# Decoder block on eight cores: the core's own tile in a fixed slot, value products in pairs, expert weights loaded later, and a new order of the steps

**Profiler page.** The page is one execution under the profiler, slowest core; times in us unless marked ns, Lnnn a source line. Parts: engine busy times, 40 slices in busy tenths (PEclk is TensorE's granted clock), DMA queues, the critical chain, the costliest instruction groups (busy, mean ns, idle before and its releaser), DMA issues.

```text
span 110.0 us, 3368 instructions; the slowest of 8 cores (108.7 to 110.0 us)
## 1 busy us (share of the span) xinstructions
PE 101.0 (92%) x1376; PEld 78.0 (71%) x1376; DVE 74.3 (68%) x235; ACT 61.7 (56%) x138; POOL 38.5 (35%) x77
## 2 busy tenths in 40 slices
PE   5999997797999999999999979999997879999991
PEld 3788786575768666566666748867875769897990
DVE  5975456754998999989878623176157688198831
ACT  0516754562767778799874687785562329422320
POOL 6972152440482864822440391300011392000000
PEclk9999999999999999999999999999999967999999
DMA  2646456676008974475350000000000000000000
GB/s 58 124 103 181 92 135 155 165 231 162 5 9 237 226 266 145 131 226 156 97 164 0 0 6 0 6 0 6 0 0 0 9 0 0 0 0 0 6 0 24
DMA packets 5267, 8.60 MB, mean 78 GB/s; under 512 B 1121, under 2 KB 3601, under 8 KB 5169
## 3 DMA queue, kind: packets, MB, share of 16 engines
q0 software_dynamic: 1360, 4.48, 13.6%
q1 hardware_dynamic: 3442, 3.56, 12.7%
q10 hardware_dynamic: 450, 0.35, 1.7%
HBM read 7.60 MB, written 0.66 MB: 75 GB/s over the span
## 4 chain that ended last, share of the span: by engine, by line
PE 84%; DVE 7%; issue 4%; ACT 3%; POOL 1%
PE bank L1290 7%; PE bank L1482 7%; PE bank L1065 7%; PE bank L1268 6%; PE bank L1061 6%; PE bank L1491 6%; PE bank L1374 5%; PE bank L1392 4%; PE bank L1245 4%; PE bank L1146 3%; PE bank L1349 3%; PE bank L1200 3%; PE bank L1180 2%; PE bank L1248 2%; PE bank L1154 2%
## 5 line engine op out<-in xcount | busy, mean ns | idle before, releaser
L889 DVE TENSOR_REDUCE nmax<-bank 128x1 f32<-128x384 f32 (+1 forms) x32 | 19.0, 618 | 2.0 <-PE bank L1250 2.0
L702 ACT ACTIVATE prob<-bank 128x512 f32<-128x512 f32 x28 | 16.3, 596 | 3.6 <-PE bank L1268 3.2
L576 POOL TENSOR_TENSOR rstd<-veps,neghalf 128x2 f32<-128x2 f32 (+1 forms) x8 | 5.4, 682 | 19.9 <-DVE veps L827 19.8
L873 DVE TENSOR_REDUCE nmax<-bank 128x4 f32<-128x1024 f32 (+1 forms) x8 | 7.3, 953 | 6.6 <-PE bank L1154 6.6
L750 ACT ACTIVATE prob<-bank 77x512 f32<-77x512 f32 x16 | 8.7, 593 | 3.2 <-PE bank L1378 3.2
L1268 PE MATMUL bank<-Qs,Ks 83*128 83x128 bf16 x112 | 10.5, 220 | 0.0
L571 POOL TENSOR_SCALAR_AFFINE_SELECT prob<-prob 128x512 f32<-128x512 f32 x8 | 5.1, 636 | 15.0 <-ACT prob L702 14.9
L1482 PE MATMUL bank<-xownT,mw_sb 128*128 128x128 f32 x64 | 9.4, 301 | 0.0
L1268 PEld LDWEIGHTS bank<-Qs,Ks 83*128 83x128 bf16 x112 | 7.2, 98 | 2.9 <-issue 0.8
L1290 PE MATMUL bank<-prob,Vs 128*32 128x128 f32 x224 | 9.2, 279 | 0.0
L668 ACT ACTIVATE prob<-bank 128x768 f32<-128x768 f32 x8 | 6.2, 811 | 5.1 <-PE bank L1185 5.1
(11 more groups left out here) (171 smaller groups left out, 229.0 us busy)
## 6 DMA issues: line engine op xcount, KB each, us to landing
mw_sb<-in_mw POOLq DMA_DIRECT2D x8, 512.0 KB, 4.4
Ks<-k_scr SPq DMA_DIRECT2D x4, 288.0 KB
Qs<-q_scr SPq DMA_DIRECT2D x3, 192.0 KB
late_sb<-in_late SPq DMA_DIRECT2D x1, 390.0 KB, 4.9
k_scr<-kparts SPq DMA_DIRECT2D x3, 128.0 KB, 2.7
x_sb<-in_x SPq DMA_DIRECT2D x2, 128.0 KB, 3.1
before_sb<-in_before POOLq DMA_DIRECT2D x1, 256.0 KB, 4.9
q_scr<-qparts SPq DMA_DIRECT2D x3, 64.0 KB, 3.1
```

Source lines behind the costliest of these rows:

```text
L702: act.activation(prob[n % PRB][:, i * S:(i + 1) * S], ps[k][:], ACT.Exp).then_inc(s_exp, 1)
L873: ins = dve.tensor_reduce(nmax0[n % 2][:, lt], four[:, :, cols], AX.X, ALU.max, negate=True)
L889: dve.tensor_reduce(nmax[n - NG][:, i:i + 1], ps[k][:, 0:key_blocks(n) * P], AX.X, ALU.max, negate=True)\
```

**Timings so far.**

| | us |
|---|---|
| median of three timed runs | 112.79 (112.4 to 112.95) |
| the profiled execution's own time | 111.84 |
| its span on the slowest core (core 7; the others 108.7 to 109.8) | 110.0 |
| TensorE matmul busy | 101.0 (92%) |
| VectorE busy | 74.3 (68%) |
| ScalarE busy | 61.7 (56%) |
| GpSimd busy | 38.5 (35%) |
| share of TensorE in the chain of work that ended last | 84% |

**Computes.**

```python
x = x + attn(layernorm(x), W_qkv, W_o)            # x (2, 512, 128), 16 heads of 8, causal, ALiBi
x = x + mlp(cross_attn(layernorm(x), ctx))        # 77 context rows of 96, 16 heads, MLP 128 -> 256 -> 128
# mixture of experts, 8 experts, each takes the best 128 of 512 tokens
probs = softmax(layernorm(x) @ gate_w)
top_p, top_idx = top_k(transpose(probs), 128)
y = gelu(x[top_idx] @ w1) @ w2 * top_p
x = x + scatter_add(y, top_idx)
```

**Change tried.**

- The tiles now sit in slots. The core's own tile is always slot 2; tile 0 takes the place that the own tile leaves. VectorE forms the slots from the transposed, normalised tiles with masked multiply-adds (`slots_in`), GpSimd does it for the residual (`slot_residual`, `px`) and the tie-breaking rows (`before_in_slots`, `bf`). Both slots 2 and 3 need the last tile.
- The own products of TensorE (`own_xn`), their copy, and the sums `x_pick` go.
- Value products of two groups accumulate into one bank, side by side in a 32-wide window (`v_window`), so that there is one copy, transposition and division for two groups.
- Ranking compares the first three slots as soon as they are known, and the fourth by itself. Experts begin when slot 2 is ready.
- Every expert weight load waits until the stacks have been read (`stacks_read`), `before_sb` too.
- The warm-up products fall from 30 to 24, seven idle products ahead of the second transposition go and four are put in ahead of the last MLP steps; `ORDER_TABLE` is new as a whole. GpSimd's program from the attention's end on is now `p2 0, ca 7, bf, ca 8, ca 9, mw 4, p2 1, ca 10, ca 11, mw 5, px 0, px 1, p2 2, px 2, mw 6, px 3, mw 7, p3 0`.

```diff
+def in_pairs(tile):
+
+    return tile.rearrange("p t (h w) -> p t h w", w=VW)[:, :, :, 0:2 * VROW].rearrange("p t h (b e) -> p t h b e", b=2)
...
+OWN = 2
+SLOT_TILE = {0: 1, 1: 2, 3: 3}
 M_BLOCKS = ((0, 1), (2,), (3,))
-G_BLOCKS = ((0, 1), (2,), (3,))
+P_BLOCKS = ((0, 1, 2), (3,))
+
+
+def known_after(slot):
+    return block_of(Q_BLOCKS, SLOT_TILE.get(slot, NT - 1)) + 1
 
...
-ls 0, fx, ls 1, p1 0, lx 0, p1 1, wqs, xt 0 0, fill 7 7, lx 1, hr, xc 0 0, xt 1 1, kz1 2, xc 1 1, qproj 0 3, kz 0 2,
-qproj 1 4, q0c 3, kz 1 2, kproj 0 6, qpart 0 4, kproj 1 7, kza 6, qwrite 0, qrest 0 4, mx0 0 0 1 2 3, kpart 0 0 6,
...
+xc 0 2, xt 0 2, xt 1 6, ls 0, ls 1, kproj 0 3, qproj 0 7, xc 1 6, kza 3, lx 0, q0c 7, wqs, kpart 0 0 3, fx, lx 1, dc,
+kpart 1 0 2, hr, qpart 0 0, kpart 0 1 3, kpart 1 1 2, kz 0 6, kproj 1 2, kz 1 6, qproj 1 0, kz1 6, mr0 0 4 5 6 7,
+krest 0 0 3, vc 0 1, krest 1 0 2, kpart 0 2 3, np0 0, vproj 0 1, mr0 1 0 1 2 3, krest 0 1 3, qrest 0 0, kpart 1 2 2,
...
+ra 6 5, ge 1 5, px 3, kb 7 7, wt, eo 2 1, ra 7 3, re 0 1, eo 3 1, re 1 1, ge 2 3, eh 6 2, re 2 1, mw 7, re 3 1,
+re 4 5, re 5 5, eo 4 5, p3 0, eo 5 5, re 6 6, p3 1, ge 3 6, re 7 3, p3 2, ge 4 4, ptc 1 5, eh 7 2, ge 5 3, ge 6 2,
+eo 6 6, ge 7 2, at 1, eo 7 3
 """
 ORDER = [(what, *map(int, args)) for what, *args in
...
-    HIDDEN = 3
-    WARM = 30
+    HIDDEN = 4
+    WARM = 24
...
+        y_sets = ((0, 1, 2, 3), (4, 5), (6,), (7,))
+
+        def v_window(tile, h, second):
+
+            at = VROW + VW * h - (VROW if second else 0)
+            return tile[:, at:at + VW]
+
+        def y_of(e, k):
+            i = e - y_sets[block_of(y_sets, e)][0]
+            return ps[k][:, i * C:(i + 1) * C]
 
...
+            def stacks_read():
+
+                for i in range(NG // 2):
+                    if new(s_kstack[i], 16 * HALVES):
+                        pool.wait_ge(s_kstack[i], 16 * HALVES)
+                    if new(s_qstack[i], 16 * PARTS):
+                        pool.wait_ge(s_qstack[i], 16 * PARTS)
+
+            def load_before():
+                stacks_read()
+                pool.dma_start(before_sb[:], before).then_inc(s_before, 16)
 
             def head_weights():
...
+            def before_in_slots():
+
+                pool.wait_ge(s_before, 16)
+                pool.wait_ge(s_shares, 1)
+                for slot, t in SLOT_TILE.items():
+                    pool.tensor_scalar(before_at[:, slot * P:(slot + 1) * P], before_sb[:, t * P:(t + 1) * P],
+                                       rest_sb[:, t:t + 1], tie_sb[:, t:t + 1], ALU.mult, ALU.add)
+                to = before_at[:, OWN * P:(OWN + 1) * P]
+                link(pool.tensor_scalar(to, before_sb[:, 0:P], own_sb[:, 0:1], None, ALU.mult))
+                for t in range(1, NT):
+                    link(pool.tensor_scalar(before_share[:], before_sb[:, t * P:(t + 1) * P], own_sb[:, t:t + 1], None, ALU.mult))
+                    ins = pool.tensor_tensor(to, to, before_share[:], ALU.add)
+                    if t < NT - 1:
+                        link(ins)
+                ins.then_inc(s_beforeat, 1)
+
+            def slot_residual(m):
+
+                if m == OWN:
+                    shares = [(t, own_sb[:, t:t + 1]) for t in range(NT)]
+                else:
+                    t = SLOT_TILE[m]
+                    shares = [(0, own_sb[:, t:t + 1]), (t, rest_sb[:, t:t + 1])]
+                to, onto = x_at[:, m], b2_sb
+                if new(s_late, 48):
+                    pool.wait_ge(s_late, 48)
+                if m:
+                    pool.wait_ge(s_at, m)
+                if new(s_shares, 1):
+                    pool.wait_ge(s_shares, 1)
+                for i, (t, share) in enumerate(shares):
+                    if new(s_res, block_of(Q_BLOCKS, t) + 1):
+                        pool.wait_ge(s_res, block_of(Q_BLOCKS, t) + 1)
+                    link(pool.tensor_scalar(share_of[:], x_sb[:, t], share, None, ALU.mult))
+                    ins = pool.tensor_tensor(to, onto, share_of[:], ALU.add)
+                    onto = to
+                    if i < len(shares) - 1:
+                        link(ins)
+                ins.then_inc(s_at, 1)
 
             def first_causal(n, p):
 
@@ -585,29 +668,14 @@
             def third_deviation(m):
                 deviation(M_BLOCKS[m], s_var3, s_rstd3, m + 1)
...
-            def add_bias(m):
-                tiles = Q_BLOCKS[m]
-                if new(s_late, 48):
-                    pool.wait_ge(s_late, 48)
-                pool.wait_ge(s_xn2, m + 1)
-                xb = x_sb[:, span(tiles)]
-                pool.tensor_tensor(xb, xb, b2_sb.unsqueeze(1).to_broadcast([P, len(tiles), C]), ALU.add)\
-                    .then_inc(s_b2, 1)
...
             def weights(i):
                 tile, src = ((mw1_sb, mw1), (mw2_sb, mw2))[2 * i // WEIGHT_PIECES]
                 n = 2 * E // WEIGHT_PIECES
                 at = i % (WEIGHT_PIECES // 2) * n
+                stacks_read()
                 pool.dma_start(tile[:, at:at + n], src[:, at:at + n]).then_inc(s_moew, 16)
...
-            pool.wait_ge(s_mlpres, len(M_BLOCKS))
-            for t in range(NT):
-                ins = pool.tensor_scalar(x_pick[:, t], x_sb[:, t], own_sb[:, t:t + 1], None, ALU.mult)
-            link(ins)
-            link(pool.tensor_tensor(x_pick[:, 0:2], x_pick[:, 0:2], x_pick[:, 2:4], ALU.add))
-            pool.tensor_tensor(x_own[:], x_pick[:, 0], x_pick[:, 1], ALU.add).then_inc(s_xown, 1)
...
-            def copy_oT(n, k):
-                width = W if n < NG else P
-                if new(s_pv, n + 1):
-                    act.wait_ge(s_pv, n + 1)
-                if n >= 2:
-                    if new(s_oTp, n - 1):
-                        act.wait_ge(s_oTp, n - 1)
-                act.copy(oT[n % 2][:, 0:width], ps[k][:, 0:width]).then_inc(s_oT, 1)
+            def copy_oT(u, k):
+                width = W if u < NG // 2 else P
+                if new(s_pv, 2 * u + 2):
+                    act.wait_ge(s_pv, 2 * u + 2)
+                if u >= 2:
+                    if new(s_oTp, u - 1):
+                        act.wait_ge(s_oTp, u - 1)
+                act.copy(oT[u % 2][:, 0:width], ps[k][:, 0:width]).then_inc(s_oT, 1)
 
...
+            def constants():
+                dve.wait_ge(s_ident, 1)
+                dve.tensor_copy(identb[:], ident[:])
+                dve.tensor_scalar(negidentb[:], ident[:], -1.0, None, ALU.mult).then_inc(s_identb, 1)
+                dve.tensor_reduce(headmask[:], ident[:].rearrange("p (i j d) -> p j i d", i=NG, j=G), AX.XY, ALU.add)\
+                    .then_inc(s_headmask, 1)
 
...
+            def slots_in(q, k):
+
+                def share(to, turned, part, of, onto):
+                    return dve.scalar_tensor_tensor(to, turned, part[:, of:of + 1], onto, ALU.mult, ALU.add)
+
+                dve.wait_ge(s_xnT2p, q + 1)
+                turned = {t: ps[k][:, i * P:(i + 1) * P] for i, t in enumerate(Q_BLOCKS[q])}
+                if q == 0:
+                    dve.wait_ge(s_shares, 1)
+                    link(dve.tensor_tensor(first_shares[:], turned[0].unsqueeze(1).to_broadcast([P, NT, P]),
+                                           own_sb[:].unsqueeze(2).to_broadcast([P, NT, P]), ALU.mult))
+                    share(ownT[:], turned[1], own_sb, 1, first_shares[:, 0])
+                else:
+                    dve.wait_ge(s_slotT, q)
+                    t = Q_BLOCKS[q][0]
+                    to = share(xnT[:, OWN * P:(OWN + 1) * P] if t == NT - 1 else ownT[:], turned[t], own_sb, t, ownT[:])
+                    if t == NT - 1:
+                        to.then_inc(s_slotT, 1)
+                m = [m for m, t in SLOT_TILE.items() if t in turned][0]
+                share(xnT[:, m * P:(m + 1) * P], turned[SLOT_TILE[m]], rest_sb, SLOT_TILE[m], first_shares[:, SLOT_TILE[m]])\
+                    .then_inc(s_slotT, 1)
 
             def cross_maxima(t, *to):
...
-                        ins = pe.matmul(to[VW * i:VW * i + VW, q:W], Vs[:, j, G * i + n, :],
-                                        probs[:, i // 2, i % 2, cols], start=(j == 0), stop=(j == 1),
+                        ins = pe.matmul(to[VW * i:VW * i + VW, q:W], v_window(Vs[:, j], G * i + n, not first),
+                                        probs[:, i // 2, i % 2, cols], start=(first and j == 0),
+                                        stop=(not first and j == 1),
...
-            def own_xn(m, k):
-
-                if new(s_xn3, m + 1):
-                    pe.wait_ge(s_xn3, m + 1)
-                if m == 0:
-                    if new(s_ownident, 1):
-                        pe.wait_ge(s_ownident, 1)
-                    take(k, s_xownT, 1)
-                for t in M_BLOCKS[m]:
-                    ins = pe.matmul(ps[k][:, 0:P], xn[:, t], own_ident[:, t], start=(t == 0), stop=(t == NT - 1),
-                                    skip_group_check=True)
-                if m == len(M_BLOCKS) - 1:
```

(146 more changed lines are left out.)

350 lines of the change are left out of this document (181 added, 169 removed).

**After the run.** Change in run time: +1.5%.

The kernel after takes 114.70 us (median of 6 runs, 113.77 to 115.45) against 112.69 us before (6 runs, 112.19 to 113.40). The ratio is 1.015, with a 95% interval of 1.009 to 1.021: slower by 1.5%, where 109.0 us was forecast. That ratio leaves out the run of 115.43 us, in which one die ran longer than the other at a lower clock.

The account below looks back on a forecast made before the run. TensorE was taken to bound the kernel; 1.9 + 1.0 + 1.2 + 0.8 - 1.2 - 0.3 = 3.4 us saved, rounded up to 3.8 for VectorE, gave 109.0 us, 80% between 106.0 and 113.0, faster 0.80.

Parts of the forecast that it names:

- TensorE bounds the kernel, so count what is taken off it: Mid self-attention TensorE is busy 19.98 of 20 us, so work taken off it and the program's ends count.
- The strongest way to the other side is GpSimd, at about 115 us: Tie rows and residual slots on GpSimd take over 4 us each; full TensorE waits add 6 us; slower 0.13 overall.
- A shorter warm-up and no seven idle products: 1.2 us: At the start, six and seven fewer idle products could give 1.9 us; 1.2 counted, as normalised tiles come hardly that much earlier.
- Fewer transpositions and no own products, the end filled better, against stalls in cross-attention: 1.9 + 1.0 + 0.8 - 1.2 - 0.3 us, and something for VectorE: Gains: 16 fewer transpositions 1.9, eight own products 1.0, idle end filled 0.8; costs: stalls 1.2, last slot's separate ranking 0.3 us.
- the 0.4 us for VectorE: VectorE, nearly full in self-attention, loosens as its divisions halve; for this the 3.4 us sum was rounded up to 3.8.
- The stalls in cross-attention: Slots 2 and 3 wait for the last tile; only slots 0 and 1 fill that wait: 1.2 us of new stalls.
- The range of 106 to 113 us: Whole kernel's time: 80% between 106.0 and 113.0 us around 109.0 us.

**Why the prediction was wrong.**

The main cause of the slower time: TensorE stood still for 1.7 to 4.0 us at the first product that reads the key and query stacks, which are written to DRAM and read back, and on about half of the cores (26 of 48 in six executions) its clock was granted at half (1.2 of 2.4 GHz) for some 10 to 14 us. That cost the slowest core 5.7 us in that stretch against a core that kept its clock, and 2.2 us of longer waiting, more than the 3.8 us that the change was to bring. Only 24 idle products put into that wait, and 30 warm-up products instead of 24, made the same kernel take 108.3 us, against 114.7 us without them and 113.0 us or more for the kernel before beside it. With the 24 idle products alone it took 108.1 us in the one of five executions in which all cores kept the clock; in the other four, at 117.7 to 119.0 us, two neighbouring cores ran at a mean clock of 0.82 to 0.83, and the cause of that stays open.

The Trainium skill, "TensorE: Matmul & The Clock Gate", section "HAM oscillation — how this bites in real kernels", describes this mechanism: a wait for a transfer lets the clock gate throttle, and the next products start cold. The trace agrees in kind, with stretches of granted clock 0.50 that begin in the idle time or just behind it. In length of wait it isn't sharp here: a core that had waited 3.0 us kept its clock and one that had waited 2.7 us lost it.

Step by step:

- **TensorE bounds the kernel, so count what is taken off it.** This is the step that failed. Work taken off TensorE did come back in the middle and at the end, but the sum had no term for the new order of the transfers: it put at nothing the arrival of the stacks, which bounds the kernel at 25 to 26 us, and the clock that a wait there costs. The runs showed 1.7 to 4.0 us of waiting in its place (0.2 to 1.3 us before) and, on the slowest core, 5.7 us more behind it at the halved clock. The kernel before already stood on the stacks. On its core 7 the stacks were complete at 25.6 us and the product began at 25.70 us; the list of waits puts 0.8 us down to ScalarE's copy of `oT`, yet the chain showed that copy ending 0.32 us ahead:

```profile
25.00 0.38 ACT oT L711
25.38 0.32 issue
25.70 0.27 PE bank L1248
```

  There was no slack there, and the diff put two of the three query writes behind the key writes and the key reads ahead of the query reads. In the kernel before, the query reads ran while the last key parts were being written; now the DMA engines stand idle between the last write and the first data read. Two microseconds of the same stretch, before (core 7) and after (core 3; last three columns clock, DMA share, GB/s):

```profile
18.00:20.00 2.00, 1.93 (x49) 1.55 (x41) 0.45 (x3) 1.55 (x3) 0.64 (x1) 1.00 0.73 184
```

```profile
18.00:20.00 2.00, 1.66 (x30) 1.03 (x26) 0.57 (x1) 1.53 (x3) 1.05 (x2) 1.00 0.00 0
```

  With that order of transfers alone (and the query reads in halves), the kernel before took 118.1 us, and 113.9 to 114.9 us once its wait was filled with 18 idle products. With the old order of transfers put back into the kernel after it still took 113.3 to 115.1 us, so the order is not the whole of it: TensorE also comes to that product up to 1.1 us earlier (at 23.7 to 24.8 us, before at 24.8 to 25.0 us).
- **The strongest way to the other side is GpSimd, at about 115 us.** The time came out there (114.7 us) by coincidence, not for this reason. On core 2 the tie rows were made from 44 to 49 us and the residual of the slots from 59 to 72 us, and were first used at 90 and 78 us. TensorE's list of waits has none on GpSimd directly, and its waits for the normalised tiles (`xn`) behind a root on GpSimd, past the start, come to 0.6 us.
- **A shorter warm-up and no seven idle products: 1.2 us.** At the key products the gain was there: on core 2 they start at 7.46 us against 8.34 us before. It ended at the stacks: the first product on them starts at 25.5 to 28.7 us against 25.1 to 26.1 us before. With the wait filled, 30 warm-up products in place of 24 left the spans where they were (105.3 to 106.6 us against 105.0 to 106.5 us). So this term is near zero, and the time that TensorE won was spent waiting.
- **Fewer transpositions and no own products, the end filled better, against stalls in cross-attention: 1.9 + 1.0 + 0.8 - 1.2 - 0.3 us, and something for VectorE.** Between cores at full clock (core 1 before, 109.6 us; core 2 after, 104.2 us) it takes 53.5 us before and 51.1 us after from the first product on the stacks to the last cross-attention score, 2.4 us less where 1.9 - 1.2 us and the 0.4 us for VectorE were counted. From there to the last expert product it takes 27.5 and 25.0 us, 2.5 us less where 1.0 + 0.8 - 0.3 us were counted. The start gives 0.4 us. That is 5.3 us where 3.8 us was forecast; core 2 is the fastest core, and against the slowest at full clock (core 1 after, 105.9 us) it is 3.7 us. At the end, experts begin 7.6 us after the last cross-attention score, before 10.5 us, and TensorE's idle time in 14 us around this place falls from 2.2 to 0.9 us (before, core 1; after, core 2; the second number is TensorE's busy time):

```profile
79.00:93.00 14.00, 11.82 (x122) 9.91 (x118) 9.74 (x47) 6.31 (x17) 5.30 (x9) 1.00 0.01 2
```

```profile
76.00:90.00 14.00, 13.10 (x141) 11.48 (x137) 9.29 (x47) 6.50 (x17) 1.81 (x3) 1.00 0.01 4
```

  The stalls in cross-attention are about 0.9 us (waits for `nmp`, `q2T` and `nmT`), near the 1.2 us that were counted. VectorE was not loosened: it is busy 75.4 us in all on core 2 against 74.3 us on core 7 before, and 19.39 of 20 us from 30 to 50 us against 18.75 us, so TensorE (19.34 us there) no longer bounds that stretch alone. No run takes any of these parts alone, so how the 4.9 us of the middle and the end divide among pairing, own products and filling is not shown.
- **The range of 106 to 113 us.** It had no case in which a wait costs more than itself. With the clock held the kernel took 107.9 to 108.4 us, inside it.

**What to carry to other kernels.**

Where an order of steps is replanned, list the transfers that TensorE needs by a fixed time, and compare their landing with the product that reads them first, on every core: a wait that the profile puts down to an engine that had already finished can be a transfer, as it was here. A gap of 2 to 4 us ahead of dense work can cost more than its own length again in halved clock behind it (5.7 us behind 3.9 us here). If the transfer can't come sooner, independent work belongs into the gap, and even idle products there, with six more in the warm-up, took this kernel from 114.7 to 108.3 us.

**What was not expected of the hardware.**

- The same program has cores that keep the clock and cores that lose it, in one execution, within 1 to 2 us of waiting: after the wait of 2.0 to 4.0 us four of seven cores lost it, and with the old order of transfers put back one core kept it after 2.4 us and another lost it after 2.2 us. The fall can come while TensorE still stands: on core 4 after the change the granted clock was 0.50 from 26 to 27 us, and the next product began at 27.8 us. What decides it on a given core is not shown.
- The kernel before has a smaller fall of its own: on core 7 the clock is 0.85 in the stretch of 86 to 90 us and 0.73 in 90 to 94 us, ahead of and in the first expert products, where TensorE had been busy 3.04 of 4 us. In three later sets of the kernel before, 20 to 33 of 56 cores had a mean clock under 0.99. With the change, the wait filled and 30 warm-up products none of 32 had. The last stretch, which the change made denser, may thus be worth clock as well; no run tests it alone. The 5.3 us above hold nothing of this, as both cores there kept the clock.
- A key write of 128 KB took 3.57 us from its issue at 14.39 us until it had landed, and the first read stood behind it. The Trainium skill, "DMA: Bandwidth & Descriptors", section "Anatomy of one DMA — SWDGE (gpsimd) path", gives some 2.0 us as the fixed part of a transfer issued on GpSimd's path, most of it the receipt of the write. The key write here was issued by SyncE, and no run here separates such a part.
